# Three places in turn for V, first addends of the last three ahead of their V, and nine additions in the search

### What is the reference?

```python
for s in range(2):
    A = _adj_from_feats(Xa, W1, W2, W3)   # softmax of logits, top-p: rows of A are cut at 0.9 of their sum
    Xf = R @ Xf
    Xa = A @ Xa
    Z = Z + (Xf @ U1s[s] + Xa @ U2s[s])
Y = X + Z                                  # then a layer norm, and a second layer
```

### What was edited?

V tiles from 2 on take three places in PSUM in turn where they took two, and the transposed tiles of Xa three places in SBUF (the third in `Q`). Tile `i` now needs tile `i - 3` to be read. The loads of the transposed tiles stand elsewhere in SyncE's order: `load_xat(i + 3)` follows the store of part `i` and `load_h(i + 2)`. TensorE makes the first addends of tiles 8, 9 and 10 before the V of tile 8. In the search the V steps and the additions of R's products stand at other evaluations (there are 42 on VectorE, six a round), and there are nine additions instead of six. The two `join_flags` stand behind the last product. The first panel of R is asked for one iteration sooner.

```diff
--- before.py
+++ after.py
@@ -291,7 +291,7 @@
         u2_loaded = sem("u2_loaded")
         adj_loaded = [sem(f"adj_loaded{k}") for k in range(2)]
         ht_loaded = [sem(f"ht_loaded{k}") for k in range(2)]
-        xat_loaded = [sem(f"xat_loaded{k}") for k in range(2)]
+        xat_loaded = [sem(f"xat_loaded{k}") for k in range(3)]
         h_loaded = [sem(f"h_loaded{k}") for k in range(2)]
         g_loaded = sem("g_loaded")
         panel_loaded = [sem(f"panel_loaded{k}") for k in range(2)]
@@ -427,12 +427,29 @@
 
 
         IN_LOGITS = 2
-        V_AFTER = dict(zip(range(IN_LOGITS, NT), (4, 6, 8, 10, 12, 14, 16, 19, 22)))
-        V_SLOT = dict(zip(range(IN_LOGITS, NT), (2, 0, 1, 3, 0, 1, 3, 1, 2)))
-        RG_AFTER = dict(enumerate((24, 27, 31, 34, 38, 41)))
+        V_AFTER = dict(zip(range(IN_LOGITS, NT), (3, 5, 6, 8, 10, 12, 16, 17, 18)))
+        V_SLOT = dict(zip(range(IN_LOGITS, NT), (2, 4, 0, 2, 3, 0, 3, 4, 0)))
+        RG_AFTER = dict(enumerate((20, 23, 26, 29, 31, 33, 36, 39, 41)))
 
         def v_bank(i, j):
-            return ACC[j][0:rows(i), :] if i < IN_LOGITS else BIG[i % 2][0:rows(i), j * D:(j + 1) * D]
+            if i < IN_LOGITS:
+                return ACC[j][0:rows(i), :]
+            place = (i - IN_LOGITS) % 3
+            if place == 2:
+                return BIG[j][0:rows(i), 2 * D:3 * D]
+            return BIG[1 - place][0:rows(i), j * D:(j + 1) * D]
+
+        def xat_slot(i):
+            return i if i < IN_LOGITS else (i - IN_LOGITS) % 3
+
+        def xat_uses(i):
+            return len([k for k in range(i + 1) if xat_slot(k) == xat_slot(i)])
+
+        def xat(i, half, k=None):
+            if xat_slot(i) < 2:
+                return tr(xat_slot(i), half, k)
+            o = half * D
+            return Q[:, o:o + D] if k is None else Q[:, o + k * P:o + (k + 1) * P]
 
 
         def tail_y(i):
@@ -559,9 +576,14 @@
                     for q in (NG - 2, NG - 1):
                         sp.wait_ge(xt_stored[q % 2], 16 * xt_stores(q))
                     sp.wait_ge(h_stored, 16 * NT)
+                elif i < IN_LOGITS + 2:
+                    sp.wait_ge(v_made, i - 1)
+                elif i == IN_LOGITS + 2:
+                    sp.wait_ge(logits_made, 2 * NT)
                 else:
-                    sp.wait_ge(v_made, i - 1)
-                sp.dma_start(TR[:, (i % 2) * 2 * D:(i % 2 + 1) * 2 * D].bitcast(F32), xat_d[i]).then_inc(xat_loaded[i % 2], 16)
+                    sp.wait_ge(v_made, i - 2)
+                buf, o = (TR, xat_slot(i) * 2 * D) if xat_slot(i) < 2 else (Q, 0)
+                sp.dma_start(buf[:, o:o + 2 * D].bitcast(F32), xat_d[i]).then_inc(xat_loaded[xat_slot(i)], 16)
 
             def load_h(i):
                 if i >= 2:
@@ -590,16 +612,20 @@
                 sp.dma_start(PAN[:, (i % 2) * 2 * NW:(i % 2 + 1) * 2 * NW].bitcast(F32), panels_d[i]).then_inc(panel_loaded[i % 2], 16)
 
             for i in range(NT):
-                if i == NT - 2:
+                if i == NT - 3:
                     load_panel(0, xa_u_made, NT)
                 if i == NT - 1:
                     load_panel(1, v_made, NT)
-                if i + 2 < NT:
+                if i < IN_LOGITS:
+                    load_xat(i + 2)
+                if i == IN_LOGITS:
                     load_xat(i + 2)
                 sp.wait_ge(part_made, i + 1)
                 sp.dma_start(part_d[span(i), :], stg(i % 2, i)).then_inc(part_stored[i % 2], 16)
                 if i + 2 < NT:
                     load_h(i + 2)
+                if i >= IN_LOGITS and i + 3 < NT:
+                    load_xat(i + 3)
 
             sp.wait_ge(u2_high, 2)
             sp.wait_ge(u2_low, 2)
@@ -1712,10 +1738,8 @@
             search1(between1)
 
             choose(1, 0)
-            rg2_step(6)
-            rg2_step(7)
+            rg2_step(9)
             choose(1, 1)
-            rg2_step(8)
             link(nc.vector.tensor_scalar(half_dinv, dinv, 0.5, None, ALU.mult))
 
             def y_sum(i):
@@ -1812,13 +1836,12 @@
 
             for j in range(NT - 1):
                 weigh(1, j)
+                if j == 0:
+                    rg2_step(10)
                 if j >= 2:
                     y_sum(j - 2)
                 if j + 2 < NT:
                     choose(1, j + 2)
-                if j == 0:
-                    rg2_step(9)
-                    rg2_step(10)
                 if 2 <= j < NT - 2:
                     reciprocals(j - 1)
             weigh(1, NT - 1)
@@ -2089,7 +2112,7 @@
                 steps = [(th, uh, k) for th, uh in PASSES for k in range(KB)]
                 for m in range(first, first + count):
                     th, uh, k = steps[m]
-                    last = nc.tensor.matmul(v_bank(i, j), tr(i % 2, th, k)[:, 0:R], u2(j, uh, k), start=(m == 0),
+                    last = nc.tensor.matmul(v_bank(i, j), xat(i, th, k)[:, 0:R], u2(j, uh, k), start=(m == 0),
                                             stop=(m == 3 * KB - 1))
                 if first + count == 3 * KB:
                     last.then_inc(v_made if j else xa_u_made, 1)
@@ -2113,21 +2136,23 @@
 
 
             def v_free(i):
-                pe.wait_ge(xat_loaded[i % 2], 16 * uses(i))
-                if i < IN_LOGITS + 2:
+                pe.wait_ge(xat_loaded[xat_slot(i)], 16 * xat_uses(i))
+                if i == IN_LOGITS:
+                    pe.wait_ge(exp_made, 2 * NT - 1)
+                elif i < IN_LOGITS + 3:
                     pe.wait_ge(exp_made, 2 * NT)
                 else:
-                    pe.wait_ge(part_made, i - 1)
-                    pe.wait_ge(v_low, i - 1)
-
-            for i in range(IN_LOGITS, NT - 2):
+                    pe.wait_ge(part_made, i - 2)
+                    pe.wait_ge(v_low, i - 2)
+
+            for i in range(IN_LOGITS, NT - 3):
                 v_free(i)
                 times_u2(i, 0)
                 times_u2(i, 1)
-            for i in (NT - 2, NT - 1):
+            for i in range(NT - 3, NT):
                 v_free(i)
                 times_u2(i, 0)
-            for i in (NT - 2, NT - 1):
+            for i in range(NT - 3, NT):
                 times_u2(i, 1)
 
 
@@ -2141,10 +2166,8 @@
                     pe.wait_ge(part_made, IN_LOGITS)
                     pe.wait_ge(v_low, IN_LOGITS)
                 graph_product(i, i % 2, XA, ACC[(i + 1) % 2]).then_inc(rg_made, 1)
-                if i == 7:
-                    join_flags(NT)
-                if i == 9:
-                    join_flags(NT + 1)
+            join_flags(NT)
+            join_flags(NT + 1)
 
             def panel_of_adj2(i):
                 pe.wait_ge(row2_loaded[i % 2], 48 * uses(i))
```

### Where does the old version spend its time?

The page is one execution under the profiler, slowest core; times in us unless marked ns, Lnnn a source line. Parts: engine busy times, 40 slices in busy tenths (PEclk is TensorE's granted clock), DMA queues, the critical chain, the costliest instruction groups (busy, mean ns, idle before and its releaser), DMA issues.

```text
span 946.0 us, 10422 instructions
## 1 busy us (share of the span) xinstructions
PE 818.9 (87%) x3735; PEld 654.1 (69%) x3735; DVE 619.5 (65%) x1215; ACT 361.6 (38%) x536; POOL 124.2 (13%) x156
## 2 busy tenths in 40 slices
PE   2766899998979988978898797988887989999997
PEld 2644688886757777766676675766666778877875
DVE  6476999965558877236777788887897964530000
ACT  4655332322122222146888783025555623320000
POOL 2400100000000000000000000013556600002350
PEclk9986999999898999979899898999889999999999
DMA  8911547552320111356256565510213446526772
GB/s 289 302 48 47 221 184 270 188 201 115 146 79 27 42 46 46 97 211 205 89 178 205 197 237 172 182 52 23 68 61 103 147 123 186 163 56 231 268 258 101
DMA packets 72930, 138.72 MB, mean 147 GB/s; under 512 B 6444, under 2 KB 42512, under 8 KB 68636
## 3 DMA queue, kind: packets, MB, share of 16 engines
q1 hardware_dynamic: 72860, 137.90, 42.7%
HBM read 91.76 MB, written 46.13 MB: 146 GB/s over the span
## 4 chain that ended last, share of the span: by engine, by line
PE 49%; DVE 25%; ACT 14%; DMA 5%; issue 4%; DVEq 1%; SPq 1%; POOL 1%; ACTq 0%; POOLq 0%
PE ACC L1980 26%; ACT X L1052 9%; PE ACC L1998 7%; DVE cand L1558 3%; DVE X L1568 3%; PE BIG L1964 3%; DMA out_dram<-STG 3%; PE BIG L1952 2%; PE ACC L1898 2%; DVE X L1586 2%; PE BIG L1915 2%; PE BIG L2092 2%; PE ACC L2184 2%; DVE E L1638 2%; DVE state L1313 1%
## 5 line engine op out<-in xcount | busy, mean ns | idle before, releaser
L1980 PE MATMUL ACC<-XA,PAN 128*128 128x512 f32 (+3 forms) x1452 | 355.5, 403 | 15.7 <-DMA PAN<-panels_d 7.1
L1980 PEld LDWEIGHTS ACC<-XA,PAN 128*128 128x128 f32 (+3 forms) x1452 | 271.8, 190 | 82.3 <-issue 10.4
L1402 DVE SCALAR_TENSOR_TENSOR X<-E,state 128x1354 bf16<-128x1354 f32 (+1 forms) x75 | 118.9, 1630 | 0.1
L1052 ACT ACTIVATE X<-E,state 128x1354 bf16<-128x1354 f32 (+1 forms) x70 | 98.8, 1414 | 14.0 <-DVE state L1454 14.0
L1980 PE MATMUL ACC<-XB,PAN 128*128 128x512 f32 (+3 forms) x363 | 83.1, 390 | 0.5 <-DMA PAN<-panels_d 0.5
L1980 PEld LDWEIGHTS ACC<-XB,PAN 128*128 128x128 f32 (+3 forms) x363 | 66.5, 184 | 17.0 <-DMA PAN<-panels_d 1.4
L966 ACT CAST PAN<-BIG 128x1408 fp32r<-128x1408 f32 x33 | 43.9, 1330 | 74.0 <-PE BIG L1964 74.0
L2184 PE MATMUL ACC<-XB,PAN 128*128 128x512 f32 (+3 forms) x242 | 65.8, 433 | 0.0
L758 POOL TENSOR_TENSOR STG<-STG,AR 128x512 f32<-128x512 f32 x8 | 10.3, 1285 | 412.7 <-DMA STG<-in_x_dram 410.4
L2092 PE MATMUL BIG<-PAN,TR 128*128 128x512 f32 (+1 forms) x216 | 55.5, 420 | 9.0 <-ACT E L927 3.3
L2184 PEld LDWEIGHTS ACC<-XB,PAN 128*128 128x128 f32 (+3 forms) x242 | 50.8, 211 | 12.8
(11 more groups left out here) (262 smaller groups left out, 1076.3 us busy)
## 6 DMA issues: line engine op xcount, KB each, us to landing
PAN<-panels_d SPq DMA_DIRECT2D x22, 1408.0 KB, 6.3
panels_d<-PAN SPq DMA_DIRECT2D x11, 1408.0 KB, 5.6
AR<-in_adj_dram SPq DMA_DIRECT2D x10, 677.0 KB, 5.9
E<-in_adj_dram SPq DMA_DIRECT2D x10, 677.0 KB
E<-in_adj_dram SPq DMA_DIRECT2D x10, 640.0 KB
ht_d<-XB SPq DMA_DIRECT2D x22, 256.0 KB, 3.6
XB<-ht_d SPq DMA_DIRECT2D x11, 512.0 KB, 4.5
xat_d<-XB SPq DMA_DIRECT2D x11, 512.0 KB, 3.5
```

Source lines behind the costliest of these rows:

```text
L1052: last = nc.scalar.activation(X[0:R, N + 8:2 * N + 8].bitcast(BF16)[:, o:o + N], Et(i), f, bias=minus_try[0:R, i:i + 1], accum_out=out_[0: ...
L1402: nc.vector.scalar_tensor_tensor(out=scratch(len(evaluated))[0:R, :], in0=Et(i), scalar=t_try[0:R, i:i + 1], in1=Et(i), op0=ALU.is_gt, op1 ...
L1980: last = nc.tensor.matmul(acc[0:R, :], pan(slot, ph)[0:c, k * P:k * P + R], nat(rhs, rh, k), start=(m == 0), stop=(m == n - 1))
```

### How long did it take before?

| | |
|---|---|
| median (lowest to highest) | 946.06 us (943.81 to 947.67) |
| profiled execution: own time, span | 947.79 us, 946.0 us |
| granted TensorE clock, mean | 0.941 |
| busy: PE, DVE, ACT | 818.9 us, 619.5 us, 361.6 us |
| ScalarE evaluation (L1052): mean of one activation | 1414 ns |
| V phase and products of R on TensorE | 449.37 to 613.36 us |
| transposed tile of Xa (TR<-xat_d), issue to landing, median in 436 to 625 us | 3.7 us |
| panel of R (PAN<-panels_d), the same | 6.6 us |

### What did the forecast say?

The prediction took ScalarE to bound the search and VectorE alone to set the pace after it, to about 725 us. Search 7 us later less 4.3 us gave 2.7 us slower, 948.8 us, range 940.0 to 955.0 us.

### Did it help?

New time over old: 1.0099, so slower.

The changed kernel takes 957.05 us, the median of four runs (953.54 to 959.39); the kernel before took 946.87 us beside it. The ratio is 1.0099, with a 95% interval of 1.0074 to 1.0125. The change costs about 1%, some 9 us.

A forecast was written before the change was run, and what follows sets the result against it.

The forecast's parts named there:

- V starts sooner and would be done by 502 us without stops: V tiles on TensorE in the search: first starts some 2.7 us sooner, 6.2 us each, ending at 502 instead of 511 us.
- The last tile lands at 494.5 us, V 8 is made at 500.5 us, and ScalarE loses 5.4 us: Search: transposed tile 10, loaded behind part 7's store, delays V 8; ScalarE, wanting it at 495 us, loses about 5.4 us.
- The ninth product ends near 582 us, the last addition waits for it, and the search ends 7 us later: Search end: products start near 506 us, 8.25 us each; the addition at the last evaluation waits, ending search about 7 us later.
- Behind the search 4.3 us are won: VectorE's path after the search: three additions leave (2.1 us) and one wait for ScalarE goes (2.2 us), together 4.3 us.
- The wait of 2.2 us on VectorE for ScalarE: Behind the search: VectorE's one wait for ScalarE, held up by TensorE's third weights tile, should go, 2.2 us.
- If the tile lands in time, the search ends where it did, and the time is 941 us: Search: if the last transposed tile lands before TensorE asks, search end is unchanged, about 941 us; faster by over 0.5%: chance 0.25.
- The way to clearly slower that was named, 953 us,: Search: third panel no sooner, every addition waits for its product, search ends 11 us late, 953 us; chance of slower 0.35.
- the likeliest case: Whole kernel: search ends about 7 us later, 4.3 us won behind it, 948.8 us; within half a per cent, chance 0.4.

### Why was the prediction wrong?

The forecast was 948.8 us, no change within half a per cent, with a range of 940 to 955. Measured were 957.05 us against 946.87, ratio 1.0099 (1.0074 to 1.0125), and 957.75 against 948.16 in a second set of runs.

**The main cause is one load issued too late.** SyncE brings the transposed tile of Xa for tile 10 only after part 7 has been added and stored. TensorE stops 5.7 us for it with V 8 queued behind, and the twelve matmuls behind the stop run at a granted clock of 0.52 and take 5.0 us instead of 2.9. ScalarE, which sets the length of a round of the search, stops 7.2 us for V 8. With this one load moved ahead of the store, and nothing else changed, the kernel took 947.43 us beside 946.18, ratio 0.9999 (0.9980 to 1.0019). With the additions put back to six and the load left late it still took 955.24 us beside 946.0.

**V starts sooner and would be done by 502 us without stops.** The start was right: the first V tile of the search began at 445.95 instead of 449.37 us. The length was not. The forecast took 6.2 us a tile; in the changed kernel two tiles took 11.44 us, at a granted clock of 1.00 up to 475 us against 0.91 in the first three tiles before. With the last load moved ahead V took 53.0 us, 2.2 of them stops, so by our estimate V without stops would have ended near 497 us. The first two rounds became 2.4 us shorter (38.6 to 36.2), where about 2 us had been forecast.

**The last tile lands at 494.5 us, V 8 is made at 500.5 us, and ScalarE loses 5.4 us.** The mechanism held link by link: part 7 added, stored, `load_h`, the load, 3.63 us to its landing. The sizes did not. The tile landed at 492.8 us, 1.7 us sooner than forecast. The 24 matmuls from there to V 8 were to take 6.0 us and took 8.0, because the first twelve ran at the lower clock after the stop. So V 8 came at 500.9 us, close to the forecast by luck: two misses cancelled. ScalarE was ready at 493.7 and not at 495 us. Before the change it took V 8 at 497.31 us; in this execution the search began 0.8 us sooner, its first two rounds were 2.4 us shorter, and one copy fewer stood ahead of V 8 in the third (0.5 us). The third round grew by 7.3 us (19.1 to 26.4).

**The ninth product ends near 582 us, the last addition waits for it, and the search ends 7 us later.** This is the step that failed. Its own terms do not give 582: nine products of 8.25 us and the stop of 5.65 us before the third, from 506 us on, make 585.9. The forecast named that stop and left less than 2 us for it. Measured, the products started at 506.20, the third waited 5.99 us for its panel, and the ninth ended at 585.5 us. The last addition waited 3.66 us for it, and VectorE took up the first `choose` at 587.47 us, 10.8 us later than before. From the third to the tenth product TensorE stood for only 0.32 us, so once the third had begun the ninth could not end sooner. Six of the nine additions waited for their products, 15.7 us together, and one waited 5.3 us for part 0, since its load stands behind the store of part 10. Rounds 4 to 7 grew by 6.7 us (69.7 to 76.4), where the forecast left them 3.6 (7 less 5.4 plus 2). With six additions as before they took 69.2 us. The search took 11.6 us more (127.4 to 139.0): 2.4 less in rounds 1 and 2, 7.3 more in round 3, 6.7 more after it.

**Which miss is the larger stays open.** In the traces 3.1 us of what the forecast lacks in the search stand in rounds 4 to 7 and 1.9 us in round 3. The measured times weigh it the other way. Moving loads ahead of the stores gave back 7 to 10 us, and the forecast had 5.4 us for the late load. Going from nine additions back to six gave 1.8 us with the load late (957.05 to 955.24) and 1.3 us with all loads ahead (948.06 to 946.75), with intervals of the ratios that overlap both times.

**Behind the search 4.3 us are won.** Nearly right. That part went from 369.3 to 365.8 us in one trace and 365.2 in the other, 3.5 to 4.1 us. The wait of 2.2 us on VectorE for ScalarE is gone.

**If the tile lands in time, the search ends where it did, and the time is 941 us.** (946.06 less 4.3 is 941.8.) Wrong, and it shows the same failed step. With the last load ahead TensorE did not stop for the tile, but the search was still 134.6 us, 7.2 us longer than before: the additions waited 18.6 us for products and 5.3 us for part 0, and the kernel took 947.43 us. In the traces the nine additions make the search 7 to 8 us longer, and about 4 us come back behind it. In the medians the loss they leave is smaller, as both profiled executions with nine additions and a load moved ahead were slower than their medians by 3 to 4 us: 948.06 us with nine, 946.75 with six, both with all loads ahead, and the intervals of their ratios (1.0002 to 1.0036, 0.9993 to 1.0034) overlap.

**The way to clearly slower that was named, 953 us,** had the right elements: the third panel no sooner, the additions waiting, the search ending 11 us late (10.8 measured). It was given as an alternative to the likeliest case, though the likeliest case's own start, stop and product times add up to it. It still lacks 4 us of the 957.05, which the search does not show.

What stays open: from the two profiled executions the account is 11.6 us more in the search and 3.5 less behind it, 8.1 us; the medians say 9 to 10. The start of the search also differs between executions, from 448.5 to 451.5 us, in a part that the change does not touch: of the 3.0 us between the two executions of the changed kernel, 2.8 are there by 76 us of the span. And with six additions and the load late, the search was 4.5 us longer than before but the kernel 8 to 9 us slower.

The Trainium skill's page "DMA: Bandwidth & Descriptors", section "Anatomy of one DMA — SWDGE (gpsimd) path", says that DMA engines do not wait on semaphores, and that the wait happens on the issuing sequencer before dispatch. The traces agree for SyncE: with nine waits of 27.8 us in all for stores of parts, every load that stood later in its order stood too, the one for a free place among them. For DMAs that gpsimd issues the same section puts the fixed cost at about 2.0 us, with a term for the bytes on top. The stores here are issued by SyncE: that of part 7, of 256 KB, took 1.99 us in all, and that of part 10, beside other transfers, 6.08 us.

### What carries over to other kernels?

A third buffer is worth what the request for it can use: place the load where its buffer comes free, not behind a store and a wait that it has nothing to do with, and above all for the last tile. Before work is queued on an engine ahead of something that the critical engine wants, ask what that work itself waits for. And an addition moved into another engine's slack is free only if its operand is there by then: write the time of each product beside the time of each addition, all of them and not the last alone. A stop that a forecast names has to stand in its sum. And the price of a stop is more than its length: the twelve matmuls behind this one took 5.0 us, not 2.9.

### What did the runs show of the hardware?

In the changed kernel the granted clock of TensorE was 1.00 up to its stop of 5.69 us, 0.82 on average during it, 0.52 in the twelve matmuls behind it (5.0 us) and 1.00 again from 497.9 us on. With the load moved ahead there was no stop, the clock stayed at 1.00, and the same twelve took 2.8 us. With all loads moved ahead TensorE stopped 2.42 us at the same spot, and the twelve behind it had a granted clock of 0.60. Behind the stop before the third product the clock was 0.62 from 529.3 to 537 us, as it was there before the change (532.4 to 540.1 us).

The granted clock of TensorE was 0.86 from 588 to 760 us of the changed kernel, and 0.92 in the same stage before (577 to 754 us), for the same work. Ahead of it TensorE now idled 7.42 us at a join and 2.90 us at the first weights tile; the eleven transposes of that tile took 2.61 us, against 1.36 us for the same tile before. The part behind the search was shorter all the same, 365.8 against 369.3 us. Whether the lower clock took anything from that gain no run separates.
